# A decoder kernel: the normalised rows of every LayerNorm computed by POOL in place of DVE

**Profile.** How to read it: one execution, slowest core, us unless ns; L and a number is a source line. 1 busy time by engine, 2 the same in 40 slices (tenths; PEclk the granted TensorE clock), 3 DMA queues, 4 the chain that set the end, 5 groups by cost and what they waited for, 6 DMA issues and landing times.

```text
span 396.2 us, 6937 instructions; the slowest of 8 cores (390.7 to 396.2 us)
## 1 busy us (share of the span) xinstructions
PE 347.4 (88%) x2818; PEld 222.3 (56%) x2818; DVE 231.7 (58%) x642; ACT 184.9 (47%) x428; POOL 35.0 (9%) x58
## 2 busy tenths in 40 slices
PE   7899978889888987878878789999999779998986
PEld 3446444355555554544425568999998534555453
DVE  6674677565347373779898674231123797038654
ACT  2123424351622316589974639375425136763520
POOL 3001433001020000100001000000000000000020
PEclk9998998999988899999998999999999999989999
DMA  7899700000000190000000000000000000000000
GB/s 174 246 358 320 247 2 0 2 0 2 2 1 2 53 367 9 0 0 2 0 2 0 1 2 0 2 0 2 0 2 2 1 2 0 2 2 0 2 2 26
DMA packets 4367, 18.17 MB, mean 46 GB/s; under 512 B 1392, under 2 KB 2672, under 8 KB 3952
## 3 DMA queue, kind: packets, MB, share of 16 engines
q1 hardware_dynamic: 4336, 17.74, 14.0%
HBM read 17.47 MB, written 0.26 MB: 45 GB/s over the span
## 4 chain that ended last, share of the span: by engine, by line
PE 59%; DVE 23%; ACT 15%; issue 2%; POOL 1%; DVEq 0%; POOLq 0%
PE ps L2045 8%; PE ps L1454 8%; PE ps L1467 6%; DVE negm L626 3%; PE ps L548 3%; ACT e L715 3%; PE ps L498 2%; PE ps L532 2%; ACT e L585 2%; DVE negm L731 2%; PE ps L245 2%; PE ps L409 1%; PE ps L934 1%; DVE xn L161 1%; PE ps L1286 1%
## 5 line engine op out<-in xcount | busy, mean ns | idle before, releaser
L2045 PE MATMUL ps<-ones_bf 128*128 128x512 bf16 x248 | 78.2, 404 | 1.6 <-DVE ones_bf L2090 1.6
L175 POOL TENSOR_TENSOR rstd<-mv,neg_half 128x2 f32<-128x2 f32 x24 | 17.2, 719 | 343.4 <-DVE mv L147 300.6
L626 DVE TENSOR_REDUCE negm<-ps 128x8 f32<-128x512 f32 (+2 forms) x48 | 37.3, 815 | 4.8 <-PE ps L504 2.7
L2045 PEld LDWEIGHTS ps<-ones_bf 128*128 128x128 bf16 x248 | 22.2, 103 | 24.5 <-issue 12.3
L1495 ACT ACTIVATE scratch<-ps,weights_sb 128x256 f32<-128x256 f32 x64 | 25.6, 481 | 21.4 <-PE ps L1467 21.3
L1454 PE MATMUL ps<-weights_sb,scratch 128*128 128x128 f32 x256 | 33.2, 279 | 0.1
L1454 PEld LDWEIGHTS ps<-weights_sb,scratch 128*128 128x128 f32 x256 | 32.0, 191 | 1.7 <-DVE x_sb L1531 1.0
L1467 PE MATMUL ps<-xnT,weights_sb 128*128 128x256 f32 x128 | 31.4, 384 | 0.4 <-ACT scratch L1495 0.4
L715 ACT ACTIVATE e<-ps,negm 128x256 f32<-128x256 f32 x64 | 27.8, 489 | 3.9 <-DVE negm L731 3.7
L585 ACT ACTIVATE e<-ps 128x512 f32<-128x512 f32 (+1 forms) x40 | 19.6, 532 | 19.8 <-PE ps L532 9.1
L259 ACT ACTIVATE xnT<-ps 128x256 f32<-128x256 f32 x22 | 8.5, 386 | 41.8 <-PE ps L245 41.6
(11 more groups left out here) (345 smaller groups left out, 681.6 us busy)
## 6 DMA issues: line engine op xcount, KB each, us to landing
weights_sb<-in_weights SPq DMA_DIRECT2D x1, 6536.0 KB, 26.9
weights_sb<-in_weights SPq DMA_DIRECT2D x1, 4116.0 KB, 16.6
weights_sb<-in_weights SPq DMA_DIRECT2D x1, 1890.0 KB, 31.2
weights_sb<-in_weights SPq DMA_DIRECT2D x6, 257.5 KB, 9.3
weights_sb<-in_raw SPq DMA_DIRECT2D x1, 706.0 KB, 8.8
heads<-in_heads SPq DMA_DIRECT2D x1, 512.0 KB, 6.3
weights_sb<-in_raw SPq DMA_DIRECT2D x1, 384.0 KB, 7.0
weights_sb<-in_weights SPq DMA_DIRECT2D x1, 272.5 KB, 6.6
```

Of the source, the lines that this page charges most:

```text
L626: nc.vector.tensor_reduce(out, scores, X, ALU.max, negate=True).then_inc(V.sem, V.hit(L, "max", u))
L2045: nc.tensor.matmul(region, K.ones_bf[:, 0:P], K.ones_bf[:, 0:region.shape[1]], start=True, stop=True)
```

**Timings so far.**

| | before |
|---|---|
| time, median of 3 runs | 396.87 us (396.74 to 410.23) |
| profiled execution: time, span of its slowest core | 398.1 us, 396.2 us |
| granted TensorE clock of that core | 0.968 |
| PE busy | 347.4 us, 88% |
| DVE busy | 231.7 us, 58% |
| ACT busy | 184.9 us, 47% |
| POOL busy | 35.0 us, 9% |
| the chain that ended last: PE, DVE, ACT, POOL | 59%, 23%, 15%, 1% |

**Task.**

```python
def _layernorm(x, axis=-1, eps=1e-05):
    m = jnp.mean(x, axis=axis, keepdims=True)
    v = jnp.var(x, axis=axis, keepdims=True)
    return (x - m) / jnp.sqrt(v + eps)
```

**Patch.** The two instructions of "xn" move from DVE's part of the norm to POOL's, behind the power, with a wait of POOL for its own power. TensorE waits for POOL's semaphore instead of DVE's. The turns in ORDER are unchanged, so DVE has an empty turn where "xn" stood.

```diff
-NORM = dict(vector=["var", "xn"], gpsimd=["rstd"], tensor=["xT"], scalar=["xnT"])
+NORM = dict(vector=["var"], gpsimd=["rstd", "xn"], tensor=["xT"], scalar=["xnT"])
...
         track.plan(L, ["var"])
-        track.plan(after, ["kl"])
-        track.plan(L, ["xn"])
-        track.plan(after, ["vaug"])
+        track.plan(after, ["kl", "vaug"])
         return
...
         yield
-    dve.wait_ge(S.G.sem, S.G.at(L, "rstd"))
-    for t in range(TILES):
-        ins = nc.vector.tensor_scalar(S.xn[:, t], S.x[:, t], S.mv[:, t, 0:1], S.rstd[:, t:t + 1],
-                                      ALU.subtract, ALU.mult)
-    ins.then_inc(S.V.sem, S.V.hit(L, "xn"))
     yield
     if early:
...
     nc.gpsimd.tensor_tensor(S.rstd[:], S.mv[:, 0:TILES, 1], K.neg_half[:], ALU.pow).then_inc(S.G.sem, S.G.hit(L, "rstd"))
+    pool.wait_ge(S.G.sem, S.G.at(L, "rstd"))
+    for t in range(TILES):
+        ins = nc.gpsimd.tensor_scalar(S.xn[:, t], S.x[:, t], S.mv[:, t, 0:1], S.rstd[:, t:t + 1],
+                                      ALU.subtract, ALU.mult)
+    ins.then_inc(S.G.sem, S.G.hit(L, "xn"))
     yield
...
-    pe.wait_ge(S.V.sem, S.V.at(L, "xn"))
+    pe.wait_ge(S.G.sem, S.G.at(L, "xn"))
```

**Estimate beforehand.** The prediction took a chain of dependent steps over DVE, POOL, DVE and TensorE to bound the kernel here. It added 1.6 us for 12 longer norms, took off 1.5 us for DVE's relief: plus 0.1, 397.0 us, between 393.5 and 402.0.

**Effect.** Run time went up by 7.2%.

The changed kernel took 426.85 us (median of 4 executions, 422.69 to 427.2). The ratio to the kernel before is 1.072, 95% interval 1.058 to 1.087: slower by 7%.

A forecast was written before the change was run, and what follows sets the result against it.

The forecast's parts named there:

- The path: At the norms, dependent steps bind, not one full engine: 0.71 us of POOL, then 0.61 of DVE, then TensorE's turn.
- The instruction's length: One 128x128 subtract and multiply on POOL: cheap form, 0.37 us, 0.74 for the pair, 0.13 more than on DVE.
- The hand-over: Between power and rows: POOL to DVE becomes POOL's wait for itself, worth nothing that the prediction could see.
- How many norms pay: Of 24 norms, the 12 where TensorE already waited for the rows pay, 1.6 us added in sum.
- The relief of DVE: 22.8 us of work and waiting leave DVE's queue; at most 5 us could come back, 1.5 us counted.
- The other side named: Subtract with per-partition scalars is POOL's dear form, 0.69 us: 9.2 us over 12 norms, 406 us; slower by over 2%: 0.08.

**Why the prediction was wrong.**

The prediction was 397.0 us, between 393.5 and 402.0; measured were 426.85, 7.2% above the kernel before. The main cause: every norm is a serial chain, and its last link went from 0.61 us on DVE to 1.58 us on POOL. The kernel has 24 such norms. When the rows stayed on DVE and POOL ran two needless instructions ahead of each power, so that the chain was as long, it took 428.91 us: as slow without any row made on POOL. The longer waits cost twice, once by their length (14 to 17 us) and once by a lower granted clock of TensorE behind them (the rest of the 30 us).

- **The path.** It said that the kernel is bound here by a chain over DVE, POOL, DVE and TensorE. This was right, and the reason for the loss.
- **The instruction's length, the step that failed first.** It took the subtract and multiply for the same form as POOL's add and multiply and put one instruction at 0.37 us, 0.74 for two. It took 0.80, and two took 1.58. Measured alone, an add and multiply with constants took 298 ns at 128x128, a subtract in its place 345 more, scalars for each partition 160 more. The trace of the kernel before had a second dear form: at 128x512 POOL's multiply and minimum took 1935 ns and its maximum and add 1930, so the add and multiply at 658 was the exception among three. The pair on DVE overlapped (two of 344 ns in 0.61 us), on POOL it didn't. The Trainium skill ("GPSIMD Engine Reference", Engine selection) calls POOL roughly line-rate for operations of one input; the 298 ns of add and multiply agree with it (DVE's subtract and multiply took 344), the 803 ns of the form used here don't.
- **The hand-over.** It put POOL's wait for its own power at nothing different. It was 0.09 us, against 0.03 for the hand-over to DVE before: small.
- **How many norms pay.** It charged the 12 norms that TensorE already waited for. With 1.06 us more the slack of most others was used up: the transpose started at the rows' end in 21 of 24 norms, against 11 before. TensorE's weight loads waited 24.1 us for rows instead of 6.3, its matmuls 16.6 instead of 2.3. Where both streams' norms met, the second one's power also stood behind the first one's rows in POOL's queue.
- **The relief of DVE.** It counted 1.5 us back. The runs neither show nor exclude it: DVE's part of the chain was 91 us before and 93 after. With half the rows left out altogether and DVE free of them, each norm was still 0.28 us longer than before and the kernel 2 us slower at equal clock, where 13 such norms alone would make 3.6. Even 1.5 us would be small beside the loss.
- **The clock, which the sum did not have.** With the longer waits TensorE's median granted clock went from 0.98 to 0.94. Cores of one execution differ by 3.1 us for each 0.01 of it. Brought by that line from 418.6 us at 0.940 to a clock of 0.975, a core of the changed kernel would take about 408 us, against 394.0 for the kernel before: some 14 us are the norms' length, as much as 13 norms of 1.06 us, and some 11 the clock. The 14.3 us by which TensorE's matmuls waited longer for the rows are of the same size. The split is an estimate, since the cores of the changed kernel reached no more than 0.954, and it is that of a middle core; the slowest cores, which set the 30 us of the device time, stood at 0.917 to 0.937 and lost more by the clock. That the clock is a cause was shown by filling the waits with warming matmuls: it rose to 0.977 and more, and the time fell from 424.35 us to 413.25, although TensorE had more to do and every norm was as long. At 0.977 such a core was still 17 us slower than one of the kernel before, with the added matmuls in it. How long the clock stays down is not set by the waits alone: behind the same two norms it stood at half for 23.9 us on one core and 6.8 us on another.
- **The other side named.** It named the dear form of POOL's instruction, 0.69 us and 406 us, with a chance of 0.08. That was the right mechanism, but its 9.2 us are only two thirds of the direct part; the number of norms that pay was too low, and the clock was missing from it.

**What to carry to other kernels.**

Before a piece of work goes to a less busy engine, ask whether it is a link of a serial chain: there its length on the new engine counts, not how idle that engine is. Take that length from a row with the same operation and the same kind of scalars; on POOL a subtract in place of an add more than doubled it. And when TensorE is to wait longer for something, charge the wait once for its length, with the slack of every place it occurs in, and once more for what the lower clock will cost behind it.

**What the runs showed of the hardware that was not expected.**

- On POOL, tensor_scalar at 128x128 took 298 ns with add and multiply, 643 with subtract and multiply, 650 with multiply and minimum, and 803 with subtract, multiply and scalars for each partition. A bfloat16 output in place of float32 changed little (793 for 803). With the last form 4 columns took 387 ns, which leaves 3.4 ns for each further column ((803 - 387) / 124).
- After 3.8 us with TensorE busy 1.79 us, its granted clock stood at half for 23.9 us, though it was then busy 21.28 of them. Another core of the same execution, behind the same two norms, stood at half for 6.8 us.
- Four more matmuls of 512 columns ahead of each of the 24 waits raised the granted clock from 0.94 to 0.98 and brought the time from 424.35 us to 413.25 and 415.04.
- With DVE making the other tile's rows at the same time, POOL's instruction took 863 ns instead of 800, up to 1006; DVE's stayed at 346.
